# One query product per chunk, spread by transfers; row maxima of four heads turned together

## The edit

One product makes the queries of all heads (128 rows); ScalarE writes its high part and VectorE its low part to the buffers of att and xr, and twelve transfers of 64 KB for each chunk copy them to the three row blocks of each head in Q. The negated maxima of the four heads lie side by side in rows 96 to 103, turned by one transpose; rows 96 to 103 of K hold ones only in the head's own two rows, so the score product has 104 rows instead of 98. Row maxima and logits are kept in PSUM for the small VectorE steps, the step that adds epsilon to the variance goes to ScalarE, and the steps of finishing a chunk come two key tiles later.

```diff
-        SECOND_QUERIES = (6, 8, 12, 14)
-        COUNT_AT, XR_AT, DIVIDE_AT, GATE_AT, TURN_AT, MIX_AT, REST_AT, NORM_AT, STORE_AT = 4, 9, 8, 9, 9, 12, 13, 18, 20
+        SECOND_QUERY = 8
+        COUNT_AT, XR_AT, DIVIDE_AT, GATE_AT, TURN_AT, MIX_AT, REST_AT, NORM_AT, STORE_AT = 4, 9, 10, 11, 11, 14, 15, 20, 22
-        QUERY_AT = (19, 21, 23, 25)
+        QUERY_AT, SPREAD_AT = 21, 24
...
+                def spread_queries(c):
+                    hi, lo = query_parts()
+                    sp.wait_ge(query_hi, c + 1)
+                    for row in (0, 32):
+                        for h in range(HEADS):
+                            sp.dma_start(Q[row:row + C, c % 3, h, :].bitcast(F32), hi[h * C:(h + 1) * C, :])\
+                                .then_inc(Q_in, 16)
+                    sp.wait_ge(side_read, number_of["query", c] + 1)
+                    for h in range(HEADS):
+                        sp.dma_start(Q[64:64 + C, c % 3, h, :].bitcast(F32), lo[h * C:(h + 1) * C, :])\
+                            .then_inc(Q_in, 16)
...
-                    act.activation(Q[0:96, c % 3, h, :], side_bank(number)[0:96, :], ACT.Identity,
-                                   bias=bq_sb[:, h:h + 1]).then_inc(query_hi, 1)
+                    act.activation(query_parts()[0].bitcast(F32R), side_bank(number), ACT.Identity,
+                                   bias=bq_sb[:, 0:1]).then_inc(query_hi, 1)
...
-                    for h in range(HEADS):
-                        mm = nc.tensor.transpose(bank(ROW_BANK)[0:98, h * P:(h + 1) * P], spread[:, h, :],
-                                                 ident[:, :])
-                    mm.then_inc(max_done, 1)
+                    nc.tensor.transpose(bank(ROW_BANK)[0:MAX_END, 0:P], spread[:, :], ident[:, :])\
+                        .then_inc(max_done, 1)
...
-                        mm = nc.tensor.matmul(dst[0:96, :], wq_sb[:, h, :], XT(c), start=True, stop=True)
+                        mm = nc.tensor.matmul(dst, wq_sb[:, :], XT(c), start=True, stop=True)
...
-                        norm_begin(chain, QT, y)
+                        for t in range(QT):
+                            last = nc.vector.bn_stats(norm_stats[:, t, :], y[:, t, :])
+                        chain.link(last)
+                        for t in range(QT):
+                            last = nc.vector.bn_aggr(norm_mv[:, t, :], norm_stats[:, t, :])
+                        last.then_inc(moments_ready, 1)
...
                 def row_maxima(c, t, number, maxima):
+                    row_max = bank(ROW_BANK)[:, row_max_cols]
                     dve.wait_ge(side_read, number + 1)
+                    at_least(dve, counts_read, c - 1)
+                    at_least(dve, max_read, QT * c + t)
                     chain.link(nc.vector.tensor_reduce(row_max[:, :], maxima, AX.X, ALU.max))
-                    at_least(dve, max_done, QT * c + t)
-                    chain.link(nc.vector.scalar_tensor_tensor(spread[:, :, 96].bitcast(F32R), row_max[:, :], -2.0,
-                                                              row_max[:, :], op0=ALU.mult, op1=ALU.add))
-                    nc.vector.scalar_tensor_tensor(spread[:, :, 97], row_max[:, :], -1.0, spread[:, :, 96],
+                    chain.link(nc.vector.tensor_scalar(spread[:, MAX_ROW:MAX_END:2].bitcast(F32R), row_max[:, :],
+                                                       -1.0, None, ALU.mult))
+                    nc.vector.scalar_tensor_tensor(spread[:, MAX_ROW + 1:MAX_END:2], row_max[:, :], -1.0,
+                                                   spread[:, MAX_ROW:MAX_END:2],
                                                    op0=ALU.mult, op1=ALU.subtract).then_inc(spread_ready, 1)
```

More of the change, by code:

```diff
@@ L77, in link, with graph_kernel @@
         self.engine.wait_ge(self.semaphore, self.count)
-def graph_kernel(nc, x, adj, adj_t, weights, bias_cols, bias_rows, wq_rep, wk, bq_rep, bk_col,
+def graph_kernel(nc, x, adj, adj_t, weights, bias_cols, bias_rows, wq, wk, bq_col, bk_col,
                  wv, ws_perm, wb_cols, out):
@@ L98, in graph_kernel @@
         rows = sb("rows", [P, 2, D])
-        wq_sb = sb("wq_sb", [P, HEADS, 3 * C])
+        wq_sb = sb("wq_sb", [P, D])
         wk_sb = sb("wk_sb", [P, D])
-        bq_sb = sb("bq_sb", [3 * C, HEADS])
+        bq_sb = sb("bq_sb", [P, 1])
         bk_sb = sb("bk_sb", [P, 1])
@@ L359, in load_constant @@
                                     *((rows_1[:, r, :], bias_rows[2 + r].partition_broadcast(P)) for r in range(4)),
-                                    (wq_sb[:, :, :], wq_rep), (wk_sb[:, :], wk), (bq_sb[:, :], bq_rep),
+                                    (wq_sb[:, :], wq), (wk_sb[:, :], wk), (bq_sb[:, :], bq_col),
                                     (bk_sb[:, :], bk_col), (wv_sb[:, :], wv), (ws_sb[:, :], ws_perm),
@@ L553, in constants @@
                         scale = float(C) ** -0.5
-                        nc.vector.tensor_scalar(wq_sb[:, :, :], wq_sb[:, :, :], scale, None, ALU.mult)\
+                        nc.vector.tensor_scalar(wq_sb[:, :], wq_sb[:, :], scale, None, ALU.mult)\
                             .then_inc(head_setup, 1)
@@ L686, in _ @@
                         tail_steps(tail, HALVES, HALVES, n)
+        MAX_ROW, MAX_END = 96, 96 + 2 * HEADS
         E = sb("E", [P, 4, HEADS * CHUNK])
@@ L705, in graph_kernel @@
         first_maxima = sb("first_maxima", [P, QT, HEADS, KC])
-        row_max = sb("row_max", [P, HEADS])
-        spread = sb("spread", [P, HEADS, 98])
+        spread = sb("spread", [P, MAX_END])
         att_sums = sb("att_sums", [P, CHUNK])
@@ L750, in graph_kernel @@
         query_hi = sem("query_hi")
+        Q_in = sem("Q_in")
         gate_tanh = sem("gate_tanh")
@@ L753, in graph_kernel @@
         y_ready = sem("y_ready")
+        moments_ready = sem("moments_ready")
         y_out = sem("y_out")
@@ L777, in XT @@
             return V[:, QT * c:QT * (c + 1), :].rearrange("p t d -> p (t d)")
-        part_cols = slice(0, 16)
+        part_cols, row_max_cols, logit_cols = slice(128, 144), slice(144, 148), slice(148, 152)
         def side_order(c):
@@ L795, in side_order @@
             if c + 2 < NC:
-                for h in range(HEADS):
-                    put(QUERY_AT[h], ("query", c + 2, h))
+                put(QUERY_AT, ("query", c + 2))
             if c + 1 < NC:
@@ L806, in side_order @@
                     order[t + 4 if tile < QT - 1 else t + 2].insert(0, ("maximum", c + 1, tile))
-                assert t + 2 == NT - 1
+                assert t + 2 <= NT - 1
             return order
         def first_order():
-            steps = [("turned", 0), ("key", 0)] + [("query", 0, h) for h in range(HEADS)] + [("value", 0)]
+            steps = [("turned", 0), ("key", 0), ("query", 0), ("value", 0)]
             for kc in range(KC):
@@ L818, in first_order @@
                         steps.append((("turned", "key", "value")[TURN_KEY_VALUE.index(u)], kc + 1))
-                    if kc == 1 and u in SECOND_QUERIES:
-                        steps.append(("query", 1, SECOND_QUERIES.index(u)))
+                    if kc == 1 and u == SECOND_QUERY:
+                        steps.append(("query", 1))
                     steps.append(("first", t, h, kc))
@@ L835, in key_parts, with query_parts @@
             return E[:, 2 + kc % 2, 0:CHUNK], E[:, 2 + kc % 2, CHUNK:2 * CHUNK]
+        def query_parts():
+            return att[:, :, :].rearrange("p t d -> p (t d)"), xr[:, :, :].rearrange("p t d -> p (t d)")
         def exp_slot(t):
@@ L894, in _ @@
                     spread_keys(kc)
+                    if kc == 0:
+                        spread_queries(0)
                     for pair in range(2):
@@ L897, in _ @@
                             load_first(kc + 1, pair)
+                    if kc == 2:
+                        spread_queries(1)
                 for quarter in range(2):
@@ L908, in _ @@
                             load_q(quarter_of(c, t // 2))
+                        if c + 2 < NC and t == SPREAD_AT:
+                            spread_queries(c + 2)
                         if c > 0 and t == STORE_AT:
@@ L915, in _ @@
             def _(pool):
-                pool.memset(spread[:, :, :], 0.0).then_inc(setup_pool, 1)
+                pool.memset(spread[:, :], 0.0).then_inc(setup_pool, 1)
                 pool.wait_ge(setup_pool, 7)
                 for c in range(NC):
-                    pool.memset(K[96:98, :, c * CHUNK:(c + 1) * CHUNK].bitcast(F32), 1.0).then_inc(setup_pool, 1)
-                    pool.wait_ge(setup_pool, 7 + c + 1)
+                    own = K[MAX_ROW:MAX_END, :, c * CHUNK:(c + 1) * CHUNK]
+                    pool.memset(own.bitcast(F32), 1.0).then_inc(setup_pool, 1)
+                    pool.wait_ge(setup_pool, 7 + 3 * c + 1)
+                    pool.affine_select(out=own, in_=own.bitcast(F32), compare_op=ALU.is_ge, fill=0.0, base=0,
+                                       pattern=[[-2, HEADS], [0, CHUNK]], channel_multiplier=1)\
```

(63 more changed lines are left out.)

## The program it belongs to

```python
q = (x @ Wq + bq).reshape(n, H, C)
k = (x @ Wk + bk).reshape(n, H, C)
v = (x @ Wv + bv).reshape(n, H, C)
attn = einsum('nhc,mhc->hnm', q, k) / sqrt(C)
neg = where(adj == 0, -inf, attn)
m = max(neg, axis=-1)
e = where(adj == 0, 0, exp(neg - m))
denom = sum(e, axis=-1)
out = einsum('hnm,mhc->hnc', e / denom, v)
x_r = x @ Ws + bs
beta = sigmoid(concat([out, x_r, out - x_r]) @ Wb)
x = layernorm(x + beta * x_r + (1 - beta) * out)
```

## The kernel as it stood

| | before |
|---|---|
| median of 3 runs | 2963.74 us |
| profiled execution, its own time | 2961.91 us |
| its span | 2960.1 us |
| PE busy | 2777.7 us (94%) |
| DVE busy | 2515.0 us (85%) |
| ACT busy | 1720.9 us (58%) |
| POOL busy | 1620.5 us (55%) |
| mean granted TensorE clock | 0.97 of full speed |
| DMA moved | 803.22 MB, mean 271 GB/s |

### One profiled run, no edit

One profiled execution on the slowest core, in us unless ns is written; L12 is line 12 of the kernel. 1 busy time (PEld: TensorE's weight loads), 2 busy tenths in 40 slices (PEclk: granted clock), 3 DMA queues, 4 the chain that ended last, 5 costly groups with the idle time before them and its releaser, 6 DMA issues. The chain is left out here.

```text
span 2960.1 us, 38111 instructions
## 1 busy us (share of the span) xinstructions
PE 2777.7 (94%) x12704; PEld 1828.6 (62%) x12704; DVE 2515.0 (85%) x3692; ACT 1720.9 (58%) x1877; POOL 1620.5 (55%) x999
## 2 busy tenths in 40 slices
PE   8999999999999999998999878999999999999997
PEld 6788787778887776766887644444444444444432
DVE  6989888888888897867898898989898888888967
ACT  5676666666666656565776412555555555555565
POOL 3555554555654444425565311767777777777730
PEclk9999999999999999999999977999999999999999
DMA  9999999889998877767998645999999999999951
GB/s 377 341 347 340 341 347 346 309 335 352 352 330 316 321 283 270 270 229 284 360 372 319 222 114 164 240 233 233 234 231 229 230 234 237 236 233 233 227 134 50
DMA packets 173867, 803.22 MB, mean 271 GB/s; under 512 B 18288, under 2 KB 24176, under 8 KB 108144
## 3 DMA queue, kind: packets, MB, share of 16 engines
q1 hardware_dynamic: 139296, 681.63, 64.7%
q0 software_dynamic: 32256, 117.45, 19.9%
q10 hardware_dynamic: 2128, 1.78, 0.2%
HBM read 674.96 MB, written 2.10 MB: 229 GB/s over the span
## 5 line engine op out<-in xcount | busy, mean ns | idle before, releaser
L576 DVE TENSOR_TENSOR adj_lo<-raw,adj_hi 128x2048 fp32r<-128x2048 f32 x512 | 1200.6, 2366 | 228.8 <-ACT adj_hi L377 222.1
L377 ACT ACTIVATE adj_hi<-raw 128x2048 fp32r<-128x2048 f32 x512 | 978.7, 1916 | 475.2 <-DMA raw<-adj_t_dram 301.5
L1035 ACT ACTIVATE E<-psum 128x512 f32<-128x512 f32 x1024 | 574.3, 596 | 499.6 <-PE psum L1152 371.4
L933 POOL TENSOR_TENSOR E_pair<-E 128x1024 f32<-128x1024 f32 x224 | 574.5, 2574 | 177.1 <-DVE mask_q L1265 137.8
L1286 DVE CUSTOM_DVE_ANT_0 masked<-psum,mask_q 128x512 bf16<-128x512 f32 x896 | 568.4, 685 | 71.7 <-PE psum L1115 69.8
L457 PE MATMUL psum<-adj_hi,x_hi 128*128 128x512 f32 x2048 | 588.6, 410 | 36.8 <-POOL x_lo L340 19.1
L1152 PE MATMUL psum<-Q,K 98*128 98x512 f32 x1024 | 569.0, 589 | 0.0
L464 PE MATMUL psum<-adj_lo,x_hi 128*128 128x512 f32 x2048 | 554.1, 393 | 12.2 <-DVE adj_lo L576 12.1
L460 PE MATMUL psum<-adj_hi,x_lo 128*128 128x512 f32 x2048 | 559.5, 396 | 4.1 <-issue 4.1
L457 PEld LDWEIGHTS psum<-adj_hi,x_hi 128*128 128x128 f32 x2048 | 387.1, 192 | 146.1 <-issue 42.6
L464 PEld LDWEIGHTS psum<-adj_lo,x_hi 128*128 128x128 f32 x2048 | 386.4, 189 | 101.3 <-DVE adj_lo L576 20.0
(11 more groups left out here) (157 smaller groups left out, 2092.2 us busy)
## 6 DMA issues: line engine op xcount, KB each, us to landing
raw<-adj_t_dram SPq DMA_DIRECT2D x448, 1024.0 KB, 6.8
E_sum<-E_pair POOLq DMA_DIRECT2D x224, 512.0 KB, 7.3
raw<-adj_dram SPq DMA_DIRECT2D x64, 1024.0 KB, 5.8
raw_q<-adj_dram SPq DMA_DIRECT2D x128, 512.0 KB, 6.4
raw_t<-adj_t_dram SPq DMA_DIRECT2D x128, 512.0 KB, 4.7
K<-E SPq DMA_DIRECT2D x96, 64.0 KB, 2.0
out_dram<-y SPq DMA_DIRECT2D x8, 256.0 KB, 2.3
w_sb<-weights_dram ACTq DMA_DIRECT2D x1, 960.0 KB, 9.2
```

Of the source, the lines that this page charges most:

```text
L377: act.activation(adj_hi[:, slot, :], raw[:, slot, :], ACT.Copy, **sums)\
L576: nc.vector.tensor_tensor(adj_lo[:, slot, :], raw[:, slot, :], adj_hi[:, slot, :].bitcast(F32), ALU.subtract)\
L933: pool.tensor_tensor(E_pair[:, q % 2, part_], E[:, q % 2, part_], E[:, 2 + q % 2, part_], ALU.add)\
L1035: act.activation(E[:, exp_slot(t), h * CHUNK:(h + 1) * CHUNK], bank(h % 2), ACT.Exp)\
```

## Timing with the edit

Run time stayed within half a per cent, up by 0.32%.

The changed kernel takes 2972.72 us (median of 20 runs, 2960.92 to 2976.96) against 2963.65 us for the kernel before (20 runs, 2951.68 to 2968.22): ratio 1.0032, 95% interval 1.0023 to 1.0041. It is 9 us slower. Its profiled execution has a span of 2965.1 us, PE busy 2748.2 us (29.5 less), DVE 2484.6 (30.4 less), POOL 1694.2 (73.7 more; the new selects on K are 31.7 of them, most of the rest lies in the layers before, which the change does not touch).

What follows compares the result with a forecast made beforehand. DMA engines were taken to bound the attention loop of about 1,000 us, TensorE also near its limit: 965 us busy at a share of 0.97 or 0.98 saves 5 or 15 us, taken as 10; predicted 2954 us, range 2928 to 2975.

Steps and rivals of the forecast that it cites:

- the start of the stage: Ahead of the attention loop: some short products saved against one more round of transfers, counted as nothing.
- the loop was to give 10 us: Attention loop: gain taken as 10 us, between 5 us at a DMA share of 0.97 and 15 at 0.98.
- TensorE's gain: Attention loop: most of TensorE's 34 us saved turns into waiting for E_pair and its transfers.
- the floor: Attention loop: DMA busy time goes from about 950 to 965 us, and the loop can't be shorter than that.
- a share of 0.97 or 0.98: DMA busy share of the loop: at 0.97 the loop is 5 us shorter, at 0.98 15 us.
- TensorE's saving: Attention loop: query products lose 18 us and transposes 16 us, together some 34 us.
- VectorE's spreading step: Attention loop: 993 ns on 128x4 elements looks like waiting; operand in PSUM saves say 20 of 31.8 us.
- a pair of key tiles: Attention loop: accumulating transfers and loads take 5.3 + 3.2 = 8.5 us against a period of about 8.9 us.
- The query transfers: Attention loop: six chunks add 12 x 64 KB each, 4.7 MB, 14.5 us at the loads' rate.
- The strongest way to the other side: Late in each chunk, twelve small transfers precede the accumulating ones; 14.5 us added, nothing given back, 2978 us.

## Looking back

### Why the prediction was wrong

The forecast was 2954 us, 10 us faster; measured are 2972.72 us, 9 us slower. Two steps failed and share the 19 us between them about equally: the start of the stage was counted as nothing and cost 9 to 11 us, and the loop was to give 10 us and gave none. That the time still lies in the forecast's range of 2928 to 2975 us is luck, since nothing that the range was built from is what made the kernel slower.

**The main cause: passes of GpSimd at the stage's start.** The attention's score product now has eight rows of negated maxima instead of two, so eight rows of K must hold ones in the own head's rows and zeros elsewhere. GpSimd builds that with one memset and two selects for each of eight chunks; before it was the memset alone. These passes run while VectorE finishes the norm of the layer before, where VectorE is the engine that everything waits for. They hold back the reciprocal root by 2 us, and the sixteen normalizing steps on 128x128 elements go from 3.50 + 7.65 to 6.90 + 11.70 us. From the last adjacency product to the end of that norm it is 34.3 us before and 41.6 after, 7.3 us more; the queries' three fewer low-part steps, 2 us, are already taken off in it. With the passes moved behind the norm the steps took 2.14 + 2.14 us and the whole kernel 2961.44 us, 11 us less than the changed kernel and level with the one before (0.9994, 0.9979 to 1.0008). With such selects added to the kernel before, it took 2971.56 us (1.0031, 1.0016 to 1.0046), so the passes alone account for the loss.

The prediction counted the start of the stage "as nothing": some short products saved against one more round of transfers. That is the first step that failed. It weighed only the transfers, and it did not look at what the memsets had turned into, though the change to GpSimd's program has them and though the kernel before already showed the sign: its sixteen like steps of 128x128 took between 327 and 1907 ns each beside memsets.

**A rival that fell: the latency of the query transfers.** With the first two chunks' queries made by four products each, as before, and no transfers, the kernel took 2976.13 us (1.0046, 1.0028 to 1.0064). The transfers' wait lies under VectorE's work. It only becomes the next limit when GpSimd's passes are gone; VectorE then idles for 7.14 us.

**The loop: the right transfers, the wrong limit.** This is the second step that failed. The prediction said that TensorE's gain would mostly turn into waiting for the transfers that accumulate the softmax sums, and that is so. It then took the total busy time of the DMA engines as the floor, divided it by a share of 0.97 or 0.98 that they could be packed to, and put what is left at 10 us. Nothing is left: first to last score product is 1123.3 us before and 1122.9 after. Over the whole loop TensorE is busy for 18.8 us less (1058.4 to 1039.6) and waits for 18.4 us more. The floor itself does not hold the loop. With the query transfers of five chunks cut from 64 to 4 KB, the engines had some 14 us less to do and the loop took 1122.8 us. With each accumulating transfer halved in both kernels, the same stretch is 1089.6 us for the kernel before and 1055.7 for the changed one. So the change frees about 34 us of the loop, and the waits for the E_sum transfers take all of it back. The chain of waits of 1850 to 2800 us has 24.8% for these transfers in the kernel before and 48.7% in the changed one.

**The terms of the sum.** TensorE's saving was put at 34 us. The query products and transposes gave 27.5 us by the rows (24.5 + 21.2 less 8.7 + 9.5): fewer pieces, but each dearer on its own, 810 instead of 591 ns for a piece of a query product, and 9.5 us for 32 transposes where a quarter of the time of 128 would be 5.3. The score product's mean went from 590 to 595 ns with its 104 rows, but its median is 587 ns in both kernels and the granted clock of most of that stretch (1824 to 2800 us) went from 0.99 to 0.98, so a cost of the six more rows is not shown. VectorE's spreading step fell by 26.6 us, where 20 were forecast; the direction was right, and nothing of it shows in the time while the transfers hold the loop. The query transfers were put at 14.5 us of DMA time; the queue of the plain transfers went from 34.8% to 36.4% of the loop, 391 to 409 us. And the loop is 1123 us long and not about 1,000, with 9.1 us for a pair of key tiles and not 8.9.

**The strongest way to the other side** was to be query transfers that go in ahead of the accumulating ones, 14.5 us and 2978 us in all. The measured time is close to that, but by another way: the loop did not get longer, and shrinking those transfers in it changed nothing.

**What stays open.** 7.3 of the 9 us are read off the stretch up to the second norm. The rest of the first row maxima, up to the loop, takes 108.6 us before and 112.4 after; but the same code as before takes 112.2 us there in the kernel with halved transfers, so one trace of each can't say whether the change has a part in it. The loop of one and the same code took between 1116.0 and 1123.3 us, so its gain is zero only within some us; the medians bound it better: without the passes the changed kernel is 2.4 us faster than the kernel before, with an interval from 6 us faster to 2 us slower. What sets the length of each accumulating transfer, 7.2 to 7.5 us, its own work or what runs beside it, isn't told apart, since halving them lowers both.

### What to carry to other kernels

Setup work on an idle engine was not free here, where it fell beside the engine that is on the path: look at what a change adds to the programs of engines that the forecast does not name, and put such passes where nobody waits. Where the chain of waits already runs through transfers, look there first: here the work taken from the compute engines gained nothing until those transfers were smaller; halving them in both kernels is a cheap way to see what a change would be worth. A cost that is hidden under another, as the query transfers here, comes up as soon as the first one is removed, so a repair gives back less than what it removes: VectorE was held up for 16 us less with the passes moved, and its second norm ended 10 us earlier.

### What the hardware showed that was not expected

**Short VectorE steps stand still for whole GpSimd passes.** A normalizing step (one tensor operand in SBUF, 128x128) takes at least 334 ns and had a median of 1906 ns in the changed kernel, the length of one select (1.91 us). Removing the passes brought all sixteen to 340 to 346 ns:

```profile
L144 DVE TENSOR_SCALAR V<-agg,norm_mv,norm_rstd x16: 334/1906/2067, 1685.1 to 1709.9; 128x128 f32<-128x128 f32 x16
```

```profile
L144 DVE TENSOR_SCALAR V<-agg,norm_mv,norm_rstd x16: 340/341/346, 1694.5 to 1713.0; 128x128 f32<-128x128 f32 x16
```

The first is the source view of the changed kernel (min/median/max ns), the second that of the kernel with the passes moved. The number of rows made no difference: a select on 2 rows had a median of 1.91 us, and so did one on 8, and the two groups of steps took 6.89 and 11.70 us beside the ones, 6.90 and 11.70 beside the others. The Trainium skill, page "SBUF — State Buffer", section "Who interferes with whom", says that tensor_scalar can run in a mode that uses the port pair shared with GpSimd, and that whoever starts second is blocked for the other's whole instruction. The trace agrees in the length, 1906 ns for a step against 1.91 us for a select; that these steps run in that mode is not to be read from it.

**A small step is faster from PSUM.** The step that writes the first part of the negated maxima, 128x4 elements, took 993 ns in the mean with its inputs in SBUF and 162 ns with its input in PSUM, beside the same GpSimd additions. The source view of the two (min/median/max ns) shows that the difference is waiting: the shortest took 166 ns before, the longest about as long as one addition into E_pair (2574 ns in the mean).

```profile
L1336 DVE SCALAR_TENSOR_TENSOR spread<-row_max x32: 166/892/2649, 1805.8 to 2821.3; 128x4 fp32r<-128x4 f32 x32
```

```profile
L1391 DVE TENSOR_SCALAR spread<-psum x32: 161/163/164, 1812.0 to 2825.5; 128x4 fp32r<-128x4 f32 x32
```

The same page says that a VectorE instruction with at most one SBUF input, outside the two-port modes, does not contend with GpSimd; the 161 to 164 ns agree. The operation changed together with the place of its input, so the two are not told apart by themselves.

**A 4 KB transfer within SBUF is hardly quicker than one of 64 KB** in the loop, where the DMA engines are busy for about 0.95 of the time: 3.6 against 4.4 us from issue to landing (medians over the loop), with 128-byte rows against 2 KB rows. The engines' own time did fall, by some 14 us for 60 such transfers.
